# Value products of an audio tower with the values stationary, in three column groups once per three steps

## The diff under test

The value products of three steps (three query tiles of one head) are made together, once per three steps. The head's values, 32 columns with the ones and padding, become the stationary operand and the weights `wT` of one query tile the 128 moving columns. The three query tiles go to three column groups, that is to partitions 0, 32 and 64 of the output bank. Their outputs are transposed, 32 rows per tile: one ScalarE copy per three steps puts them into `o_heads`, and four jobs `o_rows` at the end of each batch transpose them back (16 transposes per batch) and copy them into `o_raw`. `wT` now holds two groups of three tiles. `v_aug` and `o_raw` hold one batch instead of eight; `v_aug` is filled by one GpSimd instruction of all six tiles after the last value product of the batch before, in place of six.

```diff
-END = {(53, "F"): "o_cols0", (53, "G"): "o_cols1", (54, "F"): "out0", (54, "G"): "out1"}
+END = {(48, "F"): "o_rows0", (48, "G"): "o_rows1", (50, "F"): "o_rows2", (51, "F"): "o_rows3",
+       (53, "F"): "o_cols0", (53, "G"): "o_cols1", (54, "F"): "out0", (54, "G"): "out1"}
+GROUP = 3
+LANE = 32
+VALUES_AT = 3
...
-        v_aug = sb("v_aug", [P, B, NT, HEADS, DA])
+        v_aug = sb("v_aug", [P, NT, VW])
...
-        wT = sb("wT", [P, 2, 2, 3 * P])
-        o_raw = sb("o_raw", [P, B, NT, HEADS * DA])
+        wT = sb("wT", [P, 2, NT, GROUP, P])
+        o_heads = sb("o_heads", [GROUP * LANE, GPH, HEADS, P])
+        o_raw = sb("o_raw", [P, NT, HEADS * DA])
...
+            def values(fb):
+
+                copied(pool, front_no(fb, "v1"))
+                nc.gpsimd.tensor_tensor(v_aug[...all six tiles...], v_rows[...], vb_row[...], ALU.add).then_inc(s_v, 1)
...
+                if j == TPB + VALUES_AT and not (isinstance(b, int) and b == B - 1):
+
+                    pool.wait_ge(s_pv, (TPB // GROUP) * (b + 1))
+                    values(b + 1)
...
+                elif kind == "o_rows":
+                    h0, g = 4 * (half // GPH), half % GPH
+                    pe.wait_ge(s_o, (TPB // GROUP) * fb + GPH * (h0 + 3) + g + 1)
+                    for m in range(4):
+                        last = nc.tensor.transpose(bank[:, GROUP * LANE * m:GROUP * LANE * (m + 1)],
+                                                   o_heads[:, g, h0 + m, :], ident[0:GROUP * LANE, 0:GROUP * LANE])
...
-                i, n = steps(b, j, 3)
+                i, n = groups(b, j, 3)
...
-                    pe.wait_ge(s_wT, n + 1)
+                    pe.wait_ge(s_wT, b * TPB + i + 1)
...
                     for k in range(NT):
-                        last = mm(obank, wT[:, s, k // 3, P * (k % 3):P * (k % 3 + 1)], 
-                                  v_aug[:, b + i // TPB, k, :, :].rearrange("p h d -> p (h d)")[:, first:first + P],
-                                  k == 0, k == NT - 1)
+                        for m in range(GROUP):
+                            last = mm(pair[3][LANE * m:LANE * (m + 1), 1, 3 * P:4 * P],
+                                      v_aug[:, k, DA * h:DA * h + LANE],
+                                      wT[:, (i // GROUP) % 2, k, m, :], k == 0, k == NT - 1)
                     last.then_inc(s_pv, 1)
...
+                i, n = groups(b, j, 4)
+                if i is not None:
+                    act.wait_ge(s_pv, n + 1)
+                    nc.scalar.activation(o_heads[:, (i // GROUP) % GPH, (i // NT) % HEADS, :],
+                                         pair[3][0:GROUP * LANE, 1, 3 * P:4 * P], ACT.Copy).then_inc(s_o, 1)
                 copy_out(b, j - 1, "F", front_before(b, j, front))
...
-                i, n = steps(b, j, 4)
-                if i is not None:
-                    h = (i // NT) % HEADS
-                    at = 3 * P + DA * h - values_from(h)
-                    act.wait_ge(s_pv, n + 1)
-                    nc.scalar.activation(o_raw[:, b + i // TPB, i % NT, DA * h:DA * (h + 1)],
-                                         pair[3][:, 1, at:at + DA], ACT.Copy).then_inc(s_o, 1)
```

More of the change, by code:

```diff
@@ L85, in audio_tower_kernel @@
     TPB = HEADS * NT
+    GPH = NT // GROUP
+    VW = HEADS * DA + LANE - DA
     BIG = float(2.0 ** 80)
@@ L262, in audio_tower_kernel @@
         s_pv = sem("head_output")
-        s_o = sem("o_raw_ready")
+        s_o = sem("head_output_in_sbuf")
         s_oinv = sem("o_inverse")
@@ L334, in job_bank, with groups @@
             return pair[3][:, "FG".index(SLOT[name]), :], jobs_since(name, slot=SLOT[name])
-        def values_from(h):
-            return max(0, DA * (h + 1) - P)
+        def groups(b, j, lag):
+            i, n = steps(b, j, lag)
+            if i is None or i % GROUP != GROUP - 1:
+                return None, None
+            return i, b * (TPB // GROUP) + i // GROUP
         def apart(ins):
@@ L459, in _ @@
             nc.gpsimd.memset(pen[:, :, N:NP], 1.0).then_inc(s_mem, 1)
-            nc.gpsimd.memset(v_aug[:, :, :, :, D:DA], 1.0).then_inc(s_mem, 1)
-            pool.wait_ge(s_mem, 11)
+            nc.gpsimd.memset(v_aug[:, :, 0:HEADS * DA].rearrange("p t (h d) -> p t h d", d=DA)[:, :, :, D:DA],
+                             1.0).then_inc(s_mem, 1)
+            nc.gpsimd.memset(v_aug[:, :, HEADS * DA:VW], 0.0).then_inc(s_mem, 1)
+            pool.wait_ge(s_mem, 12)
             nc.gpsimd.affine_select(out=real[:], in_=real[:], compare_op=ALU.is_ge, fill=0.0, base=N - 1,
@@ L471, in _ @@
             nc.gpsimd.tensor_tensor(tok_rstd[:], tok_ve[:], neg_half[:, 0:1], ALU.pow).then_inc(s_bpow, 1)
-            pool.wait_ge(s_mem, 12)
+            pool.wait_ge(s_mem, 13)
             pool.wait_ge(s_small, 3)
@@ L509, in front_ops @@
                                                 ).then_inc(s_p3, 1)
[L510 to L516, removed]
+            def values(fb):
+                copied(pool, front_no(fb, "v1"))
+                nc.gpsimd.tensor_tensor(v_aug[:, :, 0:HEADS * DA].rearrange("p t (h d) -> p t h d", d=DA)[:, :, :, 0:D],
+                                        v_rows[:].rearrange("p t (h d) -> p t h d", d=D),
+                                        vb_row[:].rearrange("p (h d) -> p h d", d=D).unsqueeze(1).broadcast_to(
+                                            [P, NT, HEADS, D]), ALU.add).then_inc(s_v, 1)
             def period(b, j, front):
@@ L531, in period @@
                     front_ops(j % TPB, front)
+                if j == TPB + VALUES_AT and not (isinstance(b, int) and b == B - 1):
+                    pool.wait_ge(s_pv, (TPB // GROUP) * (b + 1))
+                    values(b + 1)
+                if isinstance(b, int) and b == 0 and j == VALUES_AT:
+                    values(0)
                 if begun(b) and j == 52:
@@ L535, in period @@
                     nc.gpsimd.tensor_tensor(o_n[:].rearrange("p t h d -> p (t h) d"),
-                                            o_raw[:, b].rearrange("p t (h d) -> p (t h) d", d=DA)[:, :, 0:D],
+                                            o_raw[:].rearrange("p t (h d) -> p (t h) d", d=DA)[:, :, 0:D],
                                             o_inv[:].rearrange("p t h -> p (t h)").unsqueeze(2).broadcast_to(
@@ L595, in _ @@
             pe.wait_ge(s_wc, 4)
-            obank = pair[3][:, 1, 3 * P:4 * P]
             def turn(bank, blocks, src):
@@ L617, in job @@
                 bank, back = job_bank(b, name)
-                i, n = steps(b, j, 4)
-                if slot == "G" and i is not None:
-                    pe.wait_ge(s_o, n + 1)
+                i, _ = steps(b, j, 4)
+                if slot == "G" and i is not None and not (isinstance(b, int) and b == 0 and i < GROUP - 1):
+                    pe.wait_ge(s_o, b * (TPB // GROUP) + (i + 1) // GROUP)
                 if name in NEEDS:
@@ L707, in period @@
                 job(b, j, "G", front)
-                i, n = steps(b, j, 3)
+                i, n = groups(b, j, 3)
                 if i is not None:
-                    s, u = i % 2, (i // NT) % 2
-                    if i % TPB == 0:
-                        pe.wait_ge(s_v, NT * (b + i // TPB + 1))
-                    pe.wait_ge(s_wT, n + 1)
-                    if not (isinstance(b, int) and b == 0 and i < 1):
+                    h = (i // NT) % HEADS
+                    if i % TPB == GROUP - 1:
+                        pe.wait_ge(s_v, b + i // TPB + 1)
+                    pe.wait_ge(s_wT, b * TPB + i + 1)
+                    if not (isinstance(b, int) and b == 0 and i < GROUP):
                         pe.wait_ge(s_o, n)
@@ L720, in period @@
                         copied(pe, number)
-                    first = values_from((i // NT) % HEADS)
                     for k in range(NT):
-                        last = mm(obank, wT[:, s, k // 3, P * (k % 3):P * (k % 3 + 1)],
-                                  v_aug[:, b + i // TPB, k, :, :].rearrange("p h d -> p (h d)")[:, first:first + P],
-                                  k == 0, k == NT - 1)
+                        for m in range(GROUP):
+                            last = mm(pair[3][LANE * m:LANE * (m + 1), 1, 3 * P:4 * P],
+                                      v_aug[:, k, DA * h:DA * h + LANE],
+                                      wT[:, (i // GROUP) % 2, k, m, :], k == 0, k == NT - 1)
                     last.then_inc(s_pv, 1)
@@ L755, in _ @@
             act.wait_ge(s_small, 3)
-            act.wait_ge(s_mem, 12)
+            act.wait_ge(s_mem, 13)
             act.wait_ge(s_ones, 2)
@@ L811, in copy_out @@
                     ins = nc.scalar.activation(v_rows[:, tiles, :], wide, ACT.Copy)
+                elif kind == "o_rows":
+                    h0, g = 4 * (half // GPH), half % GPH
+                    if half == 0 and not (isinstance(fb, int) and fb == 0):
+                        act.wait_ge(s_on, fb)
+                    ins = nc.scalar.activation(
```

(17 more changed lines are left out.)

## What the kernel has to compute

```python
def _L0_ffn_ref(x, ...):                        # x: (8, 746, 128) after tokenizer and first attention
    x = x + depthwise_conv3(x)                  # pos_w, pos_b
    q, k, v = jnp.split(x @ qkv_w.T + qkv_b, [c, 2 * c], axis=-1)
    q, k, v = split into 8 heads of 16          # (64, 746, 16)
    logits = einsum('bmd,bpd->bmp', q * scale, k)
    _, idx = lax.top_k(logits, 16)              # the 16 best keys of each query
    attn = softmax(logits at idx)
    out = einsum('bmk,bmkd->bmd', attn, v at idx)
    return merge heads(out) @ wo_w.T + wo_b
h = tokenizer(x)                                # conv over 5 taps, relu, batch norm
h = h + single_head_attention(layernorm(h))     # the "front" of a batch
h = h + _L0_ffn_ref(layernorm(h))
```

## Baseline

| | |
|---|---|
| time, median of 3 runs | 1482.22 us (1480.51 to 1482.32) |
| span of the profiled execution | 1477.9 us |
| PE (matmul) busy | 1328.1 us, 90% of the span |
| PEld (weight load) busy | 1125.1 us, 76% |
| DVE busy | 1202.1 us, 81% |
| ACT busy | 1006.6 us, 68% |
| POOL busy | 327.3 us, 22% |

### Profiler output for the unedited kernel

The page is one execution under the profiler, slowest core; times in us unless marked ns, Lnnn a source line. Parts: engine busy times, 40 slices in busy tenths (PEclk is TensorE's granted clock), DMA queues, the critical chain, the costliest instruction groups (busy, mean ns, idle before and its releaser), DMA issues. The chain is left out here.

```text
span 1477.9 us, 38087 instructions
## 1 busy us (share of the span) xinstructions
PE 1328.1 (90%) x12162; PEld 1125.1 (76%) x12162; DVE 1202.1 (81%) x1999; ACT 1006.6 (68%) x2105; POOL 327.3 (22%) x1045
## 2 busy tenths in 40 slices
PE   6954799999999899999999899999999899999996
PEld 4643588777887788777887788777887788777775
DVE  1122788998889888998889888998889888999994
ACT  1144477777777677777777677777777777776664
POOL 1003111242114211241114211241114211241111
PEclk9977799999999999999999999999999999999998
DMA  2000000010001100010001100010001100010000
GB/s 77 30 0 33 24 12 16 18 50 27 12 18 48 31 12 15 18 50 29 10 17 49 30 14 13 18 50 28 11 18 48 31 15 13 18 50 28 17 18 11
DMA packets 36802, 37.87 MB, mean 26 GB/s; under 512 B 5048, under 2 KB 36472, under 8 KB 36600
## 3 DMA queue, kind: packets, MB, share of 16 engines
q1 hardware_dynamic: 36600, 35.31, 7.7%
HBM read 22.80 MB, written 12.49 MB: 24 GB/s over the span
## 5 line engine op out<-in xcount | busy, mean ns | idle before, releaser
L554 PE MATMUL pair<-v_aug,wT 128*128 (+1 forms) x4608 | 589.7, 278 | 0.9 <-ACT o_raw L848 0.4
L554 PEld LDWEIGHTS pair<-v_aug,wT 128*128 128x128 f32 x4608 | 553.5, 193 | 19.5 <-ACT qf L809 1.5
L554 PE MATMUL pair<-stack 98*128 98x128 bf16 (+1 forms) x3072 | 478.5, 246 | 97.0 <-ACT wT L841 50.9
L554 PEld LDWEIGHTS pair<-stack 98*128 98x128 bf16 (+1 forms) x3072 | 285.6, 98 | 220.4 <-issue 151.0
L962 DVE MAX8 top_a<-pair 128x8 f32<-128x746 f32 x384 | 356.6, 929 | 67.6 <-PE pair L554 54.0
L980 DVE MAX8 top_b<-rest 128x8 f32<-128x746 f32 x384 | 358.9, 935 | 25.3 <-issue 1.6
L973 DVE MATCH_REPLACE8 rest<-top_a,pair 128x746 f32<-128x746 f32 x384 | 355.3, 925 | 0.3 <-issue 0.3
L832 ACT ACTIVATE pen<-pair,top_b 128x746 bf16<-128x746 f32 x384 | 338.9, 883 | 19.8 <-DVE top_b L980 9.9
L841 ACT ACTIVATE wT<-pair 128x768 f32<-128x768 f32 x384 | 309.7, 807 | 1.0 <-PE pair L554 1.0
L554 PE MATMUL pair<-neg_big,pen 128*128 128x128 bf16 x2304 | 309.6, 220 | 0.0
L823 ACT ACTIVATE stack<-pair 2x128 bf16<-2x128 f32 x384 | 103.3, 269 | 286.4 <-PE pair L554 267.9
(11 more groups left out here) (110 smaller groups left out, 1045.9 us busy)
## 6 DMA issues: line engine op xcount, KB each, us to landing
qk_parts<-parts SPq DMA_DIRECT2D x48, 192.0 KB, 1.9
stack<-qk_parts SPq DMA_DIRECT2D x128, 72.0 KB
stack<-qk_parts SPq DMA_DIRECT2D x128, 48.0 KB
stack<-qk_parts SPq DMA_DIRECT2D x128, 24.0 KB
x_sb<-in_x_dram SPq DMA_DIRECT2D x8, 375.0 KB
out_dram<-res SPq DMA_DIRECT2D x8, 320.0 KB
out_dram<-res SPq DMA_DIRECT2D x8, 53.0 KB
W_rows<-in_L_tok_W_dram SPq DMA_DIRECT2D x1, 320.0 KB, 3.0
```

The source lines that it names most:

```text
L554: return nc.tensor.matmul(o, lhsT=l, rhs=r, start=start, stop=stop, skip_group_check=True)
```

## Measured

The kernel now needs 19.1% more time.

The changed kernel takes 1762.62 us (median, 1759.14 to 1767.22) against 1481.37 us for the kernel before on the same chip: a ratio of 1.1908, 95% interval 1.1882 to 1.1934. It is 281 us slower; the forecast was 52 us faster.

What follows compares the result with a forecast made beforehand. The prediction took TensorE as the bound, with VectorE close behind and the bound once TensorE is relieved. Of 61 us VectorE loses to TensorE, 9 stay: 61 - 9 = 52, so 1482 - 52 = 1430 us, range 1398 to 1464.

Steps and rivals of the forecast that it cites:

- put at 61 us in the forecast: VectorE's loss to TensorE: 7.9 us per 50 steps, taken over 384 steps, gives 61 us.
- 36 matmuls side by side take 1.5 us per three steps: Value products on TensorE: with three column groups side by side, 12 intervals of 125 ns are left, 1.5 us.
- The rival, that the groups take turns in 4.5 us: Column groups take turns on TensorE: 4.5 us every third period, no relief, some 1530 us; chance of slower 0.10.
- the 0.10 that was given to "slower": Chance that the changed kernel is slower; strongest way there: column groups taking turns on TensorE, some 1530 us.
- The 0.4 us per group in its price: Extra VectorE wait if column groups take turns: 128 x 0.4 = 51 us.
- TensorE is relieved by 1.0 us a step: Value products on TensorE: 1.0 us a step leaves it, 384 us in all.
- VectorE becomes the bound at once, and 52 of the 61 us that it lost to TensorE come back: After TensorE's relief VectorE bounds the steps; of 61 us lost to TensorE, 9 stay, so 52 us are gained.
- The row: Profile row [rows 1] of the kernel before: VectorE loses 7.9 us per 50 steps to TensorE.
- One ScalarE copy replaces three: ScalarE's copies of the value products' output: one in place of three; four copies per batch are added.
- 9 us for bursts, the batch's turn and the fill of the values: Allowance of 9 us: products in bursts, next batch's operand loads at the turn, GpSimd delayed by the single fill.
- TensorE looks like the bound: Between the fronts' heavy parts TensorE is busy for 21.55 of 22 us, VectorE for 19.37.

## Looking back

### Why the prediction was wrong

**The main cause.** The change moved ScalarE's copy of the value products' output ahead of the Exp in ScalarE's queue. That copy waits for the last of the 36 matmuls, so the Exp waits behind it, and TensorE waits for the Exp before it can make transposed scores. The prediction counted the copy as a saving, one in place of three, and put its wait at nothing; that is the step that failed first. With that one copy put back behind the Exp the changed kernel took 1596.0 us instead of 1762.6; with the copy moved forward in the kernel before, and nothing else touched, it took 1838.0 us instead of 1481, and TensorE's wait for the Exp went from 50.9 to 388.6 us. In the changed kernel VectorE's wait for TensorE ahead of its first search, put at 61 us in the forecast, of which most was to go, was 185.3 us, against 54.0 in the whole trace before.

**The second cause is TensorE's clock**, for which the prediction's sum has no term. In the changed kernel the mean granted clock was 0.835, against 0.975 before. Idle matmuls, whose result nobody reads, with no wait taken away, brought the clock to 0.973 and the time to 1616.7 us. The two causes overlap: undone together they gave 220 us, to 1542.4 us, and putting the copy back alone raised the clock to 0.863. Not every wait lowers the clock: with the copy moved forward in the kernel before it stayed at 0.965, though TensorE waited 388.6 us. With the copy put back and the round of waits described next shortened, the kernel without idle matmuls still took 61 us more than with them (1527.6 at a clock of 0.872 against 1466.3 us at 0.966).

**What is left is the turn between TensorE and ScalarE**, a round of waits that comes once per step. ScalarE copies the shift row (each query's largest score, transposed by TensorE) into `stack`, makes the penalty and the Exp; TensorE then makes transposed scores and transposes the next shift row. One such round of the changed kernel, with one short copy of another result in it, measured 3.20 us, more than the 2.98 us that VectorE needs for a step. With the shift row in another bank and the penalty first in ScalarE's queue, so that the penalty left the round, the time went from 1542.4 to 1475.3 us with the same idle matmuls, and from 1596.0 to 1527.6 us with none.

Point by point:

- *36 matmuls side by side take 1.5 us per three steps*: right. They took 1.51 us, 42 ns each, where 12 had taken 1.50 us. The Trainium skill, "TensorE: Matmul & The Clock Gate", section "Part 3: Packing small matmuls — row/col tiling", says that matmuls with 32 stationary columns, each in its own column group, run concurrently; the trace agrees, with 36 in 1.51 us for float32 and 128 moving columns. The rival, that the groups take turns in 4.5 us, did not happen: the time ended on the slow side by another road, and the 0.10 that was given to "slower" was given for a reason that did not come. The 0.4 us per group in its price were given without a working.
- *TensorE is relieved by 1.0 us a step*: near, as a count of work. The busy time of the value products went from 589.7 to 242.8 us, which is 0.90 us for each of 384 steps. The clock took a part back: the matmuls that add the penalty, unchanged in number, took 365.3 us instead of 309.6.
- *VectorE becomes the bound at once, and 52 of the 61 us that it lost to TensorE come back*: this step failed too, and it failed also where neither the copy was moved nor the clock was lower. The row said who released VectorE, not why that one was late. With two thirds of the value products' instructions left out of the kernel before, evenly in each step, it took 1495.0 us, no faster; with idle matmuls that held the clock, and left TensorE 81 us less busy than before, 1492.6 us. With the turn shortened too it took 1446.2 us, against 1464.5 us for the kernel before with the turn shortened alone. The relief was worth something, 18 us, only when the turn was out of the way, and even then VectorE waited 29.9 us for TensorE. Why the relieved kernel is slower with the old turn, and not as fast as before, is not shown.
- *One ScalarE copy replaces three*: the number was right (128 copies of 0.27 us), the place in the queue was left out, and this is the main failure, 167 us. The place stands in the diff: the copy waits for TensorE's latest work, and what stands behind it is what TensorE waits for.
- *9 us for bursts, the batch's turn and the fill of the values*: not measured apart. The changed kernel with the copy put back, the turn shortened and fewer idle matmuls took 1466.3 us. The kernel before with two thirds of the value-product instructions left out, the turn shortened and idle matmuls, which has neither burst nor transposes but a different amount of idle work, took 1446.2 us.
- *The clock* was not in the sum. In the kernel before it was 1.00 in a stretch between the fronts and 0.92 at the turn of a batch, and was taken for given; with the change the mean fell from 0.975 to 0.835.

"TensorE looks like the bound" was half right. At 21.55 of 22 us busy it seemed full, and yet shortening the turn alone made the kernel before 1% faster (1464.5 us). And with the turn shortened on both sides, the change brings nothing that can be seen: 1466.3 us for its best form, with idle matmuls, against 1464.5 us. The Trainium skill, "Perfetto Trace Analysis", section "Identifying the Most-Contended Engine", calls matmul busy time not a good measure of how close TensorE is to roofline (its highest possible rate), because pipelined instructions look smaller in the trace. No run here measures that distance; what these runs add is that a high busy share does not show that TensorE's work is what limits the time.

### What to carry to other kernels

When an engine is relieved, look for the second limit before counting the gain: write down the round of waits between the in-order queues that comes back once per step, with its durations, and compare it with the next engine's time. Ask of each moved instruction what it waits for and what stands behind it; a 0.27 us copy that waits for fresh work cost 167 us here. And ask whether TensorE's remaining work still keeps its clock at 2.4 GHz: where it does not, even idle matmuls into a bank that nobody reads can pay, as they did here by 146 us and by 61 us; half as many of them were 9 us better than all.

### What the runs showed of the hardware that was not expected

- The share of busy time does not tell the clock. TensorE was busy for 74% of the span both in the kernel before with the copy moved forward and in the changed kernel with the copy moved back, yet the mean clocks were 0.965 and 0.863. The shares are not of equal work, since matmuls take longer at the lower clock: those that add the penalty took 309.9 and 352.4 us. The reason is open. In the second kernel two periods of three have no value products; but the kernel before with 8 of 12 value-product instructions left out has some in every period, is busy for 76%, and its clock was 0.876.
- Taking 8 of 12 value-product instructions from each step of the kernel before lowered the mean clock from 0.975 to 0.876; 12 bf16 idle products per step brought it back to 0.975.
- Three column groups gave 36 float32 matmuls in 1.51 us at full clock; at a granted clock of 0.50 they took longer, 2.78 us at 492.70 us in the trace of the changed kernel with the copy moved back.
